# Decoder layer on one core: the causal mask written by a TensorE product instead of added by VectorE

### What is the reference?

```python
q, k = _rope(q, k)
scores = jnp.einsum('bhqd,bhkd->bhqk', q, k)
causal = jnp.triu(jnp.ones((Sx, Sx), dtype=bool), k=1)
scores = jnp.where(causal[None, None], -jnp.inf, scores)
attn = jax.nn.softmax(scores / math.sqrt(DK), axis=-1)
out = jnp.einsum('bhqk,bhkd->bhqd', attn, v)
...
return out @ wo.T + bo
```

### What does the change do?

The mask is copied once, on GpSimd, into bf16 and repeated for four heads; the identity is copied into bf16 too. In each slot TensorE first writes identity times mask into each of the two score banks, and the score products accumulate onto it. VectorE's additions and their semaphore are gone.

```diff
@@ -174,6 +174,7 @@
         sin_sb = sb("sin_sb", [P, 2, HPU, DK])
         out_bias = sb("out_bias", [P, E])
         xn = sb("xn", [P, E])
+        ident_h, mask_h = sb("ident_h", [P, P], BF16), sb("mask_h", [P, (HPU // 2) * T], BF16)
         xnT_hi, xnT_lo = sb("xnT_hi", [P, T], F32R), sb("xnT_lo", [P, T], F32R)
         rope_c = sb("rope_c", [P, 2 * FU])
         rope_s = sb("rope_s", [P, 2 * FU])
@@ -303,7 +304,7 @@
         xnT_step = sem("xnT_step")
         qk_projected, rope_parts, rope_done = sem("qk_projected"), sem("rope_parts"), sem("rope_done")
         qk_turned, qkT_ready = sem("qk_turned"), sem("qkT_ready")
-        masked = sem("masked")
+        masks_ready = sem("masks_ready")
         scored, max_ready, exp_done = sem("scored"), sem("max_ready"), sem("exp_done")
         rsum_ready, probs_ready = sem("rsum_ready"), sem("probs_ready")
         probs_turned, probsT_ready = sem("probs_turned"), sem("probsT_ready")
@@ -398,6 +399,9 @@
             nc.gpsimd.memset(zeros[:], 0.0).then_inc(zeros_set, 1)
 
             pool.wait_ge(c_loaded, 16)
+            nc.gpsimd.tensor_copy(ident_h[:], ident).then_inc(masks_ready, 1)
+            nc.gpsimd.tensor_copy(mask_h[:].rearrange("p (h k) -> p h k", k=T),
+                                  mask_f.unsqueeze(1).broadcast_to([P, HB, T])).then_inc(masks_ready, 1)
             for a in range(2):
                 nc.gpsimd.tensor_copy(cos_sb[:, a], cos_c[:, a].unsqueeze(1).broadcast_to([P, HPU, DK]))\
                     .then_inc(tables_ready, 1)
@@ -773,10 +777,6 @@
 
                     dve.wait_ge(scored, s.count(0))
                     for a in range(2):
-                        sc = bank(S_BANK + a).rearrange("p (h k) -> p h k", k=T)
-                        nc.vector.tensor_tensor(sc, sc, mask_f.unsqueeze(1).broadcast_to([P, HB, T]), ALU.add)\
-                            .then_inc(masked, 1)
-                        dve.wait_ge(masked, s.count(-1) * 2 + a + 1)
                         nc.vector.tensor_reduce(negmax[:, a * HB:(a + 1) * HB],
                                                 bank(S_BANK + a).rearrange("p (h k) -> p h k", k=T), AX_X,
                                                 ALU.max, negate=True).then_inc(max_ready, 1)
@@ -1057,6 +1057,7 @@
 
             pe.wait_ge(c_loaded, 16)
             turn(0)
+            pe.wait_ge(masks_ready, 2)
 
             def fold_vo():
 
@@ -1101,11 +1102,14 @@
                     pe.wait_ge(qkT_ready, s.count(0))
                     if s.at_least(-1):
                         pe.wait_ge(exp_done, s.count(-1) * HPU)
+                    for a in range(2):
+                        nc.tensor.matmul(bank(S_BANK + a), ident_h[:], mask_h[:], start=True, stop=False,
+                                         skip_group_check=True)
                     for c in range(CU):
                         for a in range(2):
                             rows = slice(a * DK, (a + 1) * DK)
                             last = nc.tensor.matmul(bank(S_BANK + a)[:, c * T:(c + 1) * T], qkT[rows, 0, c, :],
-                                                    qkT[rows, 1, c, :], start=True, stop=True)
+                                                    qkT[rows, 1, c, :], start=False, stop=True, skip_group_check=True)
                     last.then_inc(scored, 1)
                 if s.has(2):
 
```

### Where does the old version spend its time?

How to read it: one execution, slowest core, us unless ns; L and a number is a source line. 1 busy time by engine, 2 the same in 40 slices (tenths; PEclk the granted TensorE clock), 3 DMA queues, 4 the chain that set the end, 5 groups by cost and what they waited for, 6 DMA issues and landing times.

```text
span 1008.4 us, 18205 instructions
## 1 busy us (share of the span) xinstructions
PE 792.5 (79%) x5716; PEld 672.6 (67%) x5717; DVE 699.0 (69%) x1724; ACT 519.5 (52%) x1566; POOL 320.7 (32%) x253
## 2 busy tenths in 40 slices
PE   0002699999999999999999998799488487888890
PEld 0002578888888888888888887567366387787770
DVE  0004888989989898998989888589965353556622
ACT  0001477777767777777677776465255132333330
POOL 1000223323233333323233333211406773046165
PEclk9999799999999999999999999899687887989996
DMA  0016950000000000000000000000001233334232
GB/s 33 29 46 189 276 159 0 0 0 0 0 0 0 0 0 0 0 0 0 0 0 0 0 0 2 1 0 1 0 1 43 73 112 89 86 105 123 82 105 71
DMA packets 59484, 40.97 MB, mean 41 GB/s; under 512 B 6854, under 2 KB 54726, under 8 KB 59460
## 3 DMA queue, kind: packets, MB, share of 16 engines
q1 hardware_dynamic: 53924, 31.17, 10.8%
q0 software_dynamic: 4096, 8.40, 2.9%
q10 hardware_dynamic: 1440, 1.11, 0.3%
HBM read 22.57 MB, written 18.09 MB: 40 GB/s over the span
## 4 chain that ended last, share of the span: by engine, by line
PE 34%; DVE 29%; ACT 12%; issue 9%; another core or an unknown queue 8%; POOL 6%; DMA 1%; DVEq 1%; ACTq 0%; POOLq 0%
ACT heads_sb L520 9%; DVE rope_s L764 7%; DVE rope_c L763 7%; PE banks L1142 6%; PE banks L1340 4%; POOL x_rows L459 3%; PE banks L1074 3%; PE banks L1076 3%; PE banks L1075 3%; POOL heads_sb L476 3%; PE banks L1083 3%; PE banks L1324 2%; DVE negmax L780 2%; DVE banks L777 2%
## 5 line engine op out<-in xcount | busy, mean ns | idle before, releaser
L418 POOL TENSOR_TENSOR qk<-rope_c,rope_s 128x1024 f32<-128x1024 f32 x64 | 152.2, 2377 | 360.1 <-DVE rope_s L764 360.1
L520 ACT ACTIVATE heads_sb<-banks,negmax 128x128 f32<-128x128 f32 x512 | 180.1, 378 | 38.7 <-DVE negmax L780 38.7
L1142 PEld LDWEIGHTS banks<-heads_sb 128*128 128x128 f32 x1024 | 124.6, 196 | 12.5 <-issue 6.6
L1142 PE MATMUL banks<-heads_sb 128*128 128x128 f32 x1024 | 129.7, 281 | 2.2 <-ACT heads_sb L513 2.2
L513 ACT ACTIVATE heads_sb<-banks 128x1024 f32<-128x1024 f32 x64 | 65.8, 1028 | 100.9 <-PE banks L1117 100.9
L520 ACT ACTIVATION_READ_ACCUMULATOR heads_sb<-banks,negmax 128x1 f32 x512 | 110.8, 216 | 0.0
L727 DVE TENSOR_TENSOR heads_sb<-heads_sb,rsums 128x512 f32<-128x512 f32 x128 | 91.5, 715 | 4.4
L620 ACT ACTIVATE corr_sb<-banks 128x256 f32<-128x256 f32 x90 | 34.6, 384 | 115.5 <-PE banks L1340 96.6
L1056 PE MATMUL banks<-cst,xn 128*128 128x128 f32 x32 | 10.5, 328 | 105.0 <-DVE xn L699 92.9
L476 POOL DMA_INDIRECT heads_sb<-y_rows,dest x64 | 60.9, 952 | 97.4 <-DMA y_rows<-corr_sb 72.6
L780 DVE TENSOR_REDUCE negmax<-banks 128x4 f32<-128x512 f32 x128 | 88.5, 692 | 4.3
(11 more groups left out here) (199 smaller groups left out, 1796.7 us busy)
## 6 DMA issues: line engine op xcount, KB each, us to landing
x_rows<-zeros SPq DMA_DIRECT2D x2, 2880.0 KB, 16.8
corr_sb<-x_rows SPq DMA_DIRECT2D x30, 192.0 KB, 2.9
y_rows<-corr_sb SPq DMA_DIRECT2D x30, 192.0 KB, 2.1
xs<-in_x SPq DMA_DIRECT2D x4, 512.0 KB, 7.0
w_sb<-in_w SPq DMA_DIRECT2D x1, 2048.0 KB, 10.2
out_x<-xs SPq DMA_DIRECT2D x8, 256.0 KB, 2.6
x_rows<-heads_sb,dest POOLq DMA_INDIRECT x64, 2.2
heads_sb<-y_rows,dest POOLq DMA_INDIRECT x64, 2.5
```

What stands on the lines that cost most here:

```text
L418: nc.gpsimd.tensor_tensor(qk[:], rope_c[:], rope_s[:], ALU.add).then_inc(rope_done, 1)
L520: nc.scalar.activation(probs[:, h, :], bank(S_BANK, 2)[:, h * T:(h + 1) * T], ACT.Exp, bias=negmax[:, h:h + 1], accum_out=sums[:, h:h + 1])\
L1142: last = nc.tensor.matmul(bank(O_BANK)[:, 0:E], probsT[:, n, :], v[:, s.parity, n * E:(n + 1) * E], start=(n == 0), stop=(n == HPU - 1))
```

### How fast was the old version?

| | |
|---|---|
| time, median of 3 runs | 1011.43 us (1003.85 to 1013.41) |
| profiled execution | span 1008.4 us, beside the three timed runs above |
| TensorE products | 792.5 us busy, 79% |
| TensorE weight loads (overlap the products) | 672.6 us, 67% |
| VectorE | 699.0 us, 69% |
| ScalarE | 519.5 us, 52% |
| GpSimd | 320.7 us, 32% |
| attention loop | from about 100 us to 620 us of the span |

### What did the forecast say?

The prediction took TensorE as the nearer limit in the attention loop: about 1.0 us of products less 0.5 us returned, put at 0.45 us a pair, made 14 us over 32 pairs; 1011.4 + 14 = 1025 us, range 1011 to 1040.

### Faster or slower?

Slower: a run takes 0.59% more time than it did.

The changed kernel took 1016.55 us (median of 20 runs, 1008.49 to 1020.65), the kernel before 1011.34 us in its 20 runs beside it: +5.2 us by the medians. The ratio is 1.0059 with a 95% interval of 1.0040 to 1.0078, so it is slower by 0.6%, small but clear of the noise. The forecast was 1025 us (+14 us).

What follows compares the result with a forecast made beforehand.

Steps and rivals of the forecast that it cites:

- TensorE is the nearer limit: In the attention loop, TensorE is busy for 15.59 us of each 16.11 us pair of slots, VectorE for 14.54.
- VectorE's additions are nearly all in slack: In the attention loop, the 128 removed additions, 88.3 us, are nearly all slack; VectorE delays TensorE only 0.35 us a pair.
- The products cost 0.92 to 1.10 us a pair: Four added mask products on TensorE cost 0.92 us a pair, or 1.10 if each two pay a run's start.
- surcharge for the start of a run: On TensorE, the first product of a run takes 0.32 us, where later ones start 0.23 us apart.
- About 0.5 us of it comes back: Per pair, the 0.35 us wait for VectorE and part of the 0.16 us wait close; the pair grows about 0.45 us.
- The idle times that the rows gave: TensorE's only idle times in a pair: 0.16 us for ScalarE's copy of turned queries and keys, 0.35 us for VectorE's rotary product.
- The products can't fill the wait for ScalarE's copy: Queued behind that copy, mask products cannot fill its 0.16 us by themselves; earlier maxima could return part of it.
- the next scores wait for neither the exponentials nor the softmax: In the attention loop, softmax work would end sooner, but TensorE's next scores wait for neither it nor the exponentials.
- The pair times 32 is the kernel: The attention loop's growth of about 0.45 us a pair, over 32 pairs, adds 14 us to the kernel.
- The two copies on GpSimd at the start: The new copies on GpSimd at the kernel's start may add a microsecond or less.
- The forecast's strongest case against itself: No surcharge and all loop waits close: pair grows 0.41 us at most, 0.1 with small gaps closed too; 1015 us.
- slower by over 1%: Outcome for the whole kernel's time, given chance 0.60; within 1% had 0.34, faster by over 1% had 0.06.

### Why was the prediction wrong in size?

**Main cause of the outcome.** In the attention loop TensorE was already busy for 15.59 us of each pair of slots of 16.11 us. The change put four mask products, 0.90 us, into it, and they filled only 0.62 us of waits. The pair grew to 16.38 us, which over 30 pairs is +8.3 us. The slot of the pair in which TensorE ran back to back grew by the whole price of its two products, from 7.63 to 8.08 us; the slot in which it had waited shrank from 8.48 to 8.30. The 86 us that VectorE was spared buy nothing in this loop once the products are in: with the products kept and VectorE's additions put back, the pair took 16.39 us.

**TensorE is the nearer limit, and VectorE's additions are nearly all in slack.** Right in the price, wrong in the path. With neither products nor additions the pair took 15.94 us: 88 us less work on VectorE were worth 0.17 us a pair, and the kernel took 0.9943 (0.9907 to 0.9979) of the time before. But TensorE alone did not set the pair. These are pieces of the chain that ended last in the kernel before, in order of time (start, us on the chain):

```profile
402.46 1.75 ACT heads_sb L520 x9
407.80 0.32 PE banks L1056
413.69 1.10 DVE rope_c L763
416.05 0.62 DVE banks L777
416.69 0.70 DVE negmax L780
```

Once a pair it ran from the exponentials (L520) over VectorE's rotary products to the transpose of the next input (L1056), along TensorE to the next projection, and back over the rotary products, one of the four mask additions (L777) and the maxima (L780) to the exponentials. Taking that 0.62 us out, with the rest of the additions, gave only 0.17 us: the transpose then still waited 0.41 us for the rotary product, which no longer waited for exponentials but for TensorE's own work.

**The products cost 0.92 to 1.10 us a pair, "about 1.0".** The step that was mis-sized, in part. They cost 0.90 us, 0.45 a slot, with no surcharge for the start of a run. The score products that follow pay that with or without them: 0.33 us from the last projection product to the scores before, 0.78 with two products between. With each product made twice it was 1.21 us, 0.43 more for two. The Trainium skill, "TensorE: Matmul & The Clock Gate", section "Back-to-back issue gap", gives 512 / 2.4 GHz plus about 2.5 ns, 216 ns, for an isolated product of 512 columns, and about 131 ns for one in a stream of weight loads and products. The 0.43 us for two agree with the first figure; the loop does not show the second, as its projections of 512 columns, a weight load with each, start 0.23 us apart.

**About 0.5 us of it comes back, so the pair grows by about 0.45 us.** The step that failed. 0.62 us came back, and the pair grew by 0.27. (The forecast's own terms, 1.0 less 0.5, make 0.5 us a pair and 16 us, not 0.45 and 14.) The idle times that the rows gave, 0.16 and 0.35 us, count from the modelled end of the matmul before. Start to start, the wait ahead of the scores was worth 0.22 us and that ahead of the input's transpose gave back 0.40 of some 0.52 (1.45 us from the turn of the probabilities before, 0.93 with each product made twice). Price and return erred the same way, so the pair grew by 0.27 us and not by 0.45; over 32 pairs that is 5.8 us of the 8.8 by which the forecast was high. The rest lies outside the steady part.

**The products can't fill the wait for ScalarE's copy, since they are queued behind it; only earlier maxima could shorten it.** Wrong. With the products in and VectorE still adding, that wait was gone as well. The products of one slot stand behind the projection from which VectorE's and ScalarE's work starts, and ahead of the next slot's turn. They push the turn back and not the exponentials, which began 1.79 us ahead of it instead of 1.35. The forecast also had the next scores wait for neither the exponentials nor the softmax. In effect they did: ScalarE's copy, for which the scores waited 0.22 us, started right behind the last exponential (404.06 us, behind 403.72). In a loop, a queue position protects a wait only within one round.

**The pair times 32 is the kernel.** Incomplete. The steady part alone gives +8.3 us, 1.0082; the ratio's interval reaches to 1.0078. In the one profiled execution of each, the rest adds up like this:

| stretch | before, us | changed, us | difference |
|---|---|---|---|
| to the turn of the fifth slot | 137.14 | 133.75 | -3.39 |
| fifth to last turn | 482.67 | 491.00 | +8.33 |
| last turn to the first cross-attention product | 18.57 | 16.50 | -2.07 |
| from there to the end | 370.02 | 374.05 | +4.03 |

The gains at the two ends of the loop go along with a higher clock. From 94 to 137 us the granted clock was 0.88 before and 0.96 changed, from the last turn to the cross-attention 0.77 and 0.90. In the long stretch behind, whose kernel code is unchanged, it was 0.86 and 0.85. That the clock is the cause is not shown: the fold of the value weights ahead of the first slot, untouched, took 3.55 us before and 2.09 changed, and the granted clock reads 1.00 in both there. Whether the first slots keep something of VectorE's relief stays open: at the same clock of 0.96 the fifth slot's turn came at 134.82 us with the additions put back and at 133.75 in the changed kernel, but at 134.44 with neither products nor additions. The two copies on GpSimd at the start, forecast at a microsecond or less, cost nothing that shows: TensorE's first product came at 92.81 us against 92.94 before. How the 2.3 us between 8.3 and the 6.0 of the ratio divide between the ends of the loop and chance was not settled; the interval is 1.9 us wide to either side.

**Range and side.** The side was right and 1011 to 1040 us held the 1016.55. The forecast's strongest case against itself, 1015 us, came near in time, but by luck: it had the pair grow by 0.1 us, from closing small gaps that no row showed, and the pair grew by 0.27. But "slower by over 1%" had 0.60, and the time lies within 1%.

### What carries over to other kernels?

Moving work from a busy engine to the one that sets the pace costs its full issue time, less the waits that it happens to fill; count those waits start to start between products, not by the idle time in a row. Price it slot by slot: here two products cost 0.45 us in the slot where TensorE ran back to back, and nothing in the one where it waited. To price such a move, run the two halves apart: the relief alone says what the old engine's work was worth (here 0.17 us of 16.11), the new work on top of the old says what it costs (here 0.28 us). The two do not add up, as both close the same waits: together they made 0.27 us, not 0.28 less 0.17. The Trainium skill, "Perfetto Trace Analysis", section "Optimization Strategy", advises to find the gaps on the engine to be optimised and what blocks there. The trace agrees: TensorE had two gaps a pair, 0.16 and 0.35 us by the rows and about 0.22 and 0.52 start to start. They were all the room that added work could fill, and the four products of 0.90 us filled 0.62 of it.

### What did the runs show of the hardware?

- A mask product of 512 columns cost TensorE about 0.23 us (0.45 for two), VectorE's addition for the same bank 0.69.
- Making a mask product again with the same weights and columns gave no discount: two more took 0.43 us where the first two took 0.45.
- Times of one and the same kernel go with the mean granted clock. Single runs of the kernel before span 1001.2 us at a mean clock of 0.946 and 1012.2 us at 0.933, 1.1%, more than the effect of the change. The clock was 1.00 from 156 to 606 us, in the steady loop, in every profile; the drops lie at its ends and in the later stages. So the pair of slots, which repeats to 0.01 or 0.02 us, told the kernels apart where single times could not.
